# A graph network's normalising: square root, reciprocal and shift done once a step instead of once a group

## The chip, the cores and the metric

The kernel runs on one core of a Trainium2 chip. The metric is the device time of one execution in microseconds (us), and the median of several runs. The core's engines are TensorE (PE, matmuls), VectorE (DVE), ScalarE (ACT), GpSimd (POOL) and SyncE (SP). They run their own instruction streams in order and meet only at semaphores. DMAs are issued from inside the streams of ACT, SP and POOL.

## What is computed

50,000 nodes with 128 features each and 25,000 edges. Three graph convolutions, a residual and a layer norm, then a typed graph convolution, a second residual and a second layer norm:

```python
def conv(h, i):                                  # i = 0, 1, 2
    msg = h[src] * edge_weight[:, None]
    agg = segment_sum(msg, dst, N)
    return agg @ W_rel[i] + b_rel[i] + h @ W_root[i]
h = relu(conv(x, 0)); h = relu(conv(h, 1)); h = conv(h, 2)
x = layernorm(x + h)                             # first norm
msg = sum over g of (type group == g) * (x[src] @ W[g] + b[g])
out = segment_sum(msg, dst, N) / max(deg, 1)
x = layernorm(x + relu(out))                     # second norm
```

`layernorm(z)` is `(z - mean) / sqrt(var + 1e-5)` over the 128 features of a node. All is float32.

## The kernel before, in words

**Tiling.** The nodes are cut into tiles of 128. Four tiles make a group (`NG = 4`), 98 groups in all (`NGP`). Two groups make a step, 49 steps in all (`STEPS`). The four passes over the nodes are `l = 0, 1, 2` (the convolutions) and `l = 3` (the typed one, `l == LAYERS`). Only `l = 2` (the third convolution with the first norm) and `l = 3` (with the second norm) normalise, and this text calls them stage 2 and stage 3. In the profiled execution stage 2 runs from about 727 us to 1038 us and stage 3 from about 1041 us to the end.

**Order of the work.** Each engine walks over the steps `m` with `walk(engine, step, edge)`: a few steps written out, a hardware loop whose body is four steps (`BODY`), more written out, another such loop, and the rest written out. Each step has two halves, `b = 0` and `b = 1`, and in half `b` of step `m` the group is `g = 2m + b`. An engine works at a group some places behind: `g.plus(-2)` is the group of two halves ago. The order inside a half is the order of the calls in `step`, which is written by hand; no engine changes it, and an engine whose next instruction waits does nothing of what stands behind it.

**A half of stage 2.** PE: the node product of the group (`nodes`, L1235 and L1244), then transposes back of the group before (`transposes_back`, L1269). DVE: the sum with the residual (`rows_out`, L969), the placement matrices for PE (`placement`, L924, three instructions), statistics (`statistics`, L982, one `bn_stats` a tile), reciprocal (L1001), mean and variance (`moments`, L993, one `bn_aggr` a tile), shift = -mean * rstd (`shift`, L1010). ACT: the square root (`deviation`, L1437), the convolution's bias from PSUM (`features`, L1400), DMA issues, then `normalise` (L1454, one activation a tile).

**A half of stage 3.** PE: node products (L1248), edge transposes (L1189), typed edge products (L1212, L1214). DVE: `residual` (L1028), `take_grade` twice (L950), the second waiting for the first, with the reciprocal between them, `placement` (L915), `statistics`, `shift`, `moments`. ACT: square root, `edge_copy` (L1352) in half 1, `normalise`, `scale_rows` (L1364), and DMA issues.

**Kept and spilled steps.** The normalised rows of steps 0 to 25 of stage 2 stay in SBUF (`kept`), those of the later steps go out to HBM only. So steps 26 to 48 of stage 2 also load their features with a DMA on ACT's queue (`load_features`, L1417), and in stage 3 only those steps load a residual (`load_residual`, L1428). In stage 2 every step loads one. `store` (L1467) writes a step's rows out.

**Chains of the norm before.** All is done by group: `moments` of group q (DVE, half h) sets `s_var`; the square root of q stands first in ACT's half h+1; the reciprocal and the shift of q are in DVE's half h+1; `normalise` of q is in ACT's half h+2.

Of the kernel before, what the change touches and what calls it, by code (L numbers as in the profile page):

```python
# [55 lines left out]
DRAIN = 2  # L56
RES_STEPS = 26
# [165 lines left out]
def gnn_kernel(nc, x, x_t, src, dst, dst_sorted, dst_lanes, dst_rows, dst_runs, etype, weight, w_rel, b_rel, w_root, w_typed, b_typed, out):  # L223
# [14 lines left out]
    with ExitStack() as ctx:  # L238
# [68 lines left out]
        ln_stats = sb("ln_stats", [P, 4, NG, 6])  # L307
        ln_mv = sb("ln_mv", [P, 4, NG, 2])
        ln_std = sb("ln_std", [P, 4, NG])
        ln_rstd = sb("ln_rstd", [P, 4, NG])  # L310
        ln_shift = sb("ln_shift", [P, 4, NG])
# [412 lines left out]
        def _(dve):  # L724
# [164 lines left out]
            def fast():  # L889
# [83 lines left out]
                def statistics(l, g):  # L973
# [4 lines left out]
                    b = g.slot(4)  # L978
                    dve.wait_ge(s_lnsum, nth(q))
                    dve.wait_ge(s_rows, nth(l * NGP + g.n, 4))  # L980
                    for j in range(NG):
                        op = dve.bn_stats(ln_stats[:, b, j, :], pre[:, step_of(g).slot(4), NG * g.slot(2) + j, :])  # L982
                    op.then_inc(s_ln, 1)

                def moments(l, g):
# [3 lines left out]
                    b = g.slot(4)  # L989
                    dve.wait_ge(s_ln, (l - LAYERS + 1) * NGP + g.n + 1)  # L990
                    dve.sem_inc(s_idle, 1)
                    for j in range(NG):
                        op = dve.bn_aggr(ln_mv[:, b, j, :], ln_stats[:, b, j, :])  # L993
                    op.then_inc(s_var, 1)

                def inverse_deviation(l, g):

                    if g.outside(NGP):
                        return
                    dve.wait_ge(s_lnstd, (l - LAYERS + 1) * NGP + g.n + 1)  # L1000
                    dve.reciprocal(ln_rstd[:, g.slot(4), :], ln_std[:, g.slot(4), :]).then_inc(s_rstd, 1)  # L1001

                def shift(l, g):

                    if g.outside(NGP):
                        return
                    q = (l - LAYERS + 1) * NGP + g.n
                    b = g.slot(4)
                    dve.wait_ge(s_rstd, q + 1)
# [59 lines left out]
                for l in range(LAYERS + 1):  # L1069
# [23 lines left out]
                    def step(m):  # L1093
# [3 lines left out]
                        for b, tiles in enumerate(HALVES):  # L1097
# [480 lines left out]
```

## Time and profile before

| | |
|---|---|
| Time, median of 3 runs | 1440.5 us (1438.33 to 1440.65) |
| The profiled execution's own time | 1439.92 us |
| Its span | 1437.8 us |
| DVE busy | 993.9 us (69%) |
| PE busy | 1197.0 us (83%) |
| ACT busy | 727.2 us (51%) |
| Square roots (L1437) | 196, 57.7 us |
| Reciprocals (L1001) | 196, 32.1 us |
| Shifts (L1010) | 196, 27.1 us |
| Mean granted TensorE clock | 0.947 of full speed |

The busy shares are means over stages that differ. The difference between span and time is 2.1 us. An engine's row in a timeline starts when the engine begins with the instruction, and the next may begin a little before the last one's end. ACTq is ACT's instruction stream issuing a DMA; while it does, nothing behind it in that stream is started.

### The profile page before, as it was taken

The page shows a single profiled execution, that of the slowest core. Times are in us where ns is not written, and L with a number is a line of the kernel's source. Part 1 is how long each engine was busy: PE and PEld are TensorE (multiplying, and loading weights), DVE is VectorE, ACT ScalarE, POOL GpSimd, SP SyncE. Part 2 cuts the span into 40 slices and gives each one's busy share as a digit, 9 for nine tenths or more (in the row PEclk, how much of TensorE's full clock was granted, in tenths as well). Part 3 has the DMA queues.
Part 4 walks back from the last instruction along what each step waited for, and adds up shares of the span by engine and source line. Part 5 has one row for each costly group of instructions (what it writes and reads, how often), then busy time and mean ns, then how long its engine had stood idle before and what let it go on. Part 6 is the DMA issues. An engine that isn't in the chain of part 4 may idle for free.

```text
span 1437.8 us, 33496 instructions
## 1 busy us (share of the span) xinstructions
PE 1197.0 (83%) x6476; PEld 862.4 (60%) x6476; DVE 993.9 (69%) x3893; ACT 727.2 (51%) x1674; POOL 837.3 (58%) x1153
## 2 busy tenths in 40 slices
PE   0699999999759999888478887777579999999995
PEld 0588888878548887666355555455335555555554
DVE  2466665655646555454369998888617999999997
ACT  0244443222114443222048887777724777777777
POOL 5776666552077777651377766662076666666620
PEclk9899999999969999999789999999869999999995
DMA  3599999999858889999779999999535776789986
GB/s 71 174 305 308 302 307 310 362 360 347 299 164 275 282 276 320 384 376 371 261 235 343 327 353 356 363 373 372 208 85 158 213 213 210 212 275 287 286 283 207
DMA packets 293064, 403.11 MB, mean 280 GB/s; under 512 B 43478, under 2 KB 202838, under 8 KB 292970
## 3 DMA queue, kind: packets, MB, share of 16 engines
q10 hardware_dynamic: 87120, 266.66, 50.2%
q1 hardware_dynamic: 180538, 83.68, 21.7%
q0 software_dynamic: 25312, 51.78, 13.2%
q8 instruction: 28, 0.46, 0.1%
q14 instruction: 66, 0.54, 0.1%
HBM read 222.78 MB, written 179.16 MB: 280 GB/s over the span
## 4 chain that ended last, share of the span: by engine, by line
PE 31%; DMA 18%; DVE 18%; issue 13%; ACT 6%; SPq 3%; ACTq 3%; POOL 3%; DVEq 1%; POOLq 0%
PE ps_node L1244 8%; PE ps_node L1235 8%; PE ps_pair L1267 7%; DVE ln_stats L982 6%; DMA feat_t<-spill 5%; DMA win<-plain_rows 3%; DMA win<-edge_rows 3%; ACT kept L1454 3%; DVE ps_pair L950 3%; DVE ln_mv L993 3%; DMA plain_rows<-gather_ring 2%; POOL gather_ring L640 2%; ACT rows L1454 2%; PE ps_pair L1212 2%; DMA edge_rows<-edge_out 2%
## 5 line engine op out<-in xcount | busy, mean ns | idle before, releaser
L640 POOL DMA_INDIRECT gather_ring<-h,src_ring x588 | 566.5, 963 | 226.6 <-issue 145.3
L1244 PEld LDWEIGHTS ps_node<-place,win 128*128 128x128 f32 x1764 | 287.4, 194 | 216.6 <-issue 183.4
L1244 PE MATMUL ps_node<-place,win 128*128 128x171 f32 (+1 forms) x1764 | 316.2, 315 | 57.7 <-DMA win<-plain_rows 55.1
L1400 ACT ACTIVATE next_t<-ps_node,rel_bt 128x512 f32<-128x512 f32 x294 | 199.7, 679 | 241.5 <-PE ps_node L1244 205.9
L924 DVE TENSOR_SCALAR place<-iota_row,window_node,window_weight 128x171 f32<-128x171 f32 (+1 forms) x882 | 282.0, 374 | 0.4
L963 DVE COPY rows<-ps_pair 128x512 f32<-128x512 f32 x196 | 135.3, 690 | 173.5 <-PE ps_pair L1267 169.8
L1454 ACT ACTIVATE rows<-resid,ln_shift,ln_rstd 128x128 f32<-128x128 f32 x576 | 235.8, 481 | 20.9 <-issue 20.8
L1235 PE MATMUL ps_node<-feat_t,root_w 128*128 128x512 f32 x380 | 202.4, 615 | 46.4 <-DMA feat_t<-spill 43.7
L640 POOL DMA_INDIRECT gather_ring<-in_x,src_ring x196 | 187.1, 955 | 71.2 <-issue 54.9
L1267 PE MATMUL ps_pair<-rel_w,next_t 128*128 128x128 f32 x1568 | 207.8, 276 | 3.1 <-ACT next_t L1400 3.1
L1267 PEld LDWEIGHTS ps_pair<-rel_w,next_t 128*128 128x128 f32 x1568 | 197.6, 192 | 3.6 <-ACT next_t L1400 3.4
L1212 PE MATMUL ps_pair<-typed_w,edge_t 128*128 128x384 f32 x392 | 174.1, 526 | 0.0
L982 DVE BATCH_NORM_STATS2 ln_stats<-resid 128x6 f32<-128x128 f32 x784 | 169.1, 277 | 0.1
L1395 ACT ACTIVATE kept<-ps_node,rel_bt 128x512 f32 (+1 forms) x104 | 71.5, 687 | 192.1 <-PE ps_node L1244 155.3
L1248 PE MATMUL ps_node<-win,place 112*128 112x128 f32 x784 | 121.5, 302 | 26.6 <-DVE place L915 26.6
L627 POOL COPY src_ring<-src_tab 128x4 int32 (+1 forms) x196 | 42.5, 217 | 156.3 <-DMA h<-rows 136.2
L1248 PEld LDWEIGHTS ps_node<-win,place 112*128 112x128 f32 x784 | 102.5, 204 | 47.7 <-DVE place L915 28.2
L950 DVE COPY_PREDICATED ps_pair<-taken,ps_pair 128x256 f32<-128x256 int32 x196 | 83.2, 425 | 50.6 <-PE ps_pair L1214 41.3
L1437 ACT ACTIVATE ln_std<-ln_mv,eps_col 128x4 f32<-128x4 f32 x196 | 57.7, 295 | 114.0 <-DVE ln_mv L993 99.6
L1235 PE MATMUL ps_node<-kept,root_w 128*128 (+1 forms) x208 | 110.3, 613 | 0.8 <-issue 0.8
L969 DVE TENSOR_TENSOR resid<-ps_pair,resid 128x512 f32<-128x512 f32 x98 | 67.2, 685 | 50.2 <-PE ps_pair L1269 46.4
L1352 ACT ACTIVATE edge_t<-ps_edge_t 128x512 f32<-128x512 f32 x98 | 58.4, 597 | 70.4 <-PE ps_edge_t L1189 44.5
(111 smaller groups left out, 1132.7 us busy)
## 6 DMA issues: line engine op xcount, KB each, us to landing
h<-rows ACTq DMA_DIRECT2D x121, 512.0 KB
win<-plain_rows SPq DMA_DIRECT2D x588, 64.0 KB
edge_rows<-edge_out ACTq DMA_DIRECT2D x98, 264.0 KB
feat_t<-in_x_t ACTq DMA_DIRECT2D x49, 512.0 KB
plain_rows<-gather_ring ACTq DMA_DIRECT2D x98, 256.0 KB
resid<-in_x ACTq DMA_DIRECT2D x49, 512.0 KB
out_x<-rows ACTq DMA_DIRECT2D x49, 512.0 KB
spill<-next_t ACTq DMA_DIRECT2D x46, 512.0 KB
```

The lines of the kernel that those rows point to most:

```text
L640: pool.indirect_dma_start(out=gather_ring[:, k.slot(4), j, 0:D], out_offset=None, in_=h_tabs[l][:, :], in_offset=bass.IndirectOffsetOnAxis ...
L924: op = dve.tensor_scalar(place[:, at, lo:hi], iota_row[:, 0:hi - lo], window_node[:, col], window_weight[:, col], ALU.is_equal, ALU.mult)
L950: dve.copy_predicated(typed_rows(h, 0), mask, typed_rows(h, t)).then_inc(s_second if t == 1 else s_third, 1)
L963: dve.tensor_copy(rows[:, m_slot, half, :], ps_rows[g.slot(2)][:, :].rearrange("p (j d) -> p j d", j=NG)).then_inc(s_rows, 1)
L982: op = dve.bn_stats(ln_stats[:, b, j, :], pre[:, step_of(g).slot(4), NG * g.slot(2) + j, :])
L1212: pe.matmul(bank, edge_t[:, k.slot(2), j * P:(j + 1) * P], typed_w[:, :, :].rearrange("p a b -> p (a b)"), start=True, stop=False)
L1235: pe.matmul(bank[:, :], root_w[:, l, :], feats_g, start=True, stop=False)
L1244: op = pe.matmul(bank[:, lo:hi], rows_j[:, 0:D], place_j, start=False, stop=(j == kind.count - 1))
L1248: op = pe.matmul(bank[:, j * D:(j + 1) * D], place_j, rows_j[:, 0:D], start=True, stop=True)
L1267: op = pe.matmul(to, of, rel_w[:, l + 1, :], start=True, stop=True)
L1400: act.activation(next_t[:, g.slot(4), :], ps_node[b][:, :], func, bias=rel_bt[:, l:l + 1]).then_inc(s_next, 1)
L1454: op = act.activation(to, pre[:, m.slot(4), NG * g.slot(2) + j, :], ACT.Identity, bias=ln_shift[:, b, j:j + 1], scale=ln_rstd[:, b, j:j + 1])
```

## The change

The square root, the reciprocal and the shift of a step's two groups are each one instruction over eight columns, once a step (196 of each become 98). They need `moments` of both groups, so `normalise` goes from `g.plus(-4)` to `g.plus(-5)`, and ACT's walk in stages 2 and 3 has one more step at the end (`NORM_DRAIN = 3`).

On ACT, half 0 of stages 2 and 3 is now: `features` (stage 2), `load_features`, `normalise`, `load_residual`, `store`, `scale_rows` (stage 3), the square root. Half 1: `features`, edge work, `normalise`, `scale_rows`. Before, the square root stood first in both halves, the residual's load ahead of `normalise`, and the store at the end of half 1.

On DVE, in stage 2 the shift is ahead of `statistics` in half 1, and the reciprocal between `statistics` and `moments` in half 0. In stage 3, what stood between the two `take_grade` was the reciprocal; now it is one of the four `bn_stats` in half 0 and the shift in half 1, and the reciprocal is between `statistics` and `moments` in half 0. `statistics` has one more `sem_inc` on DVE's own stream. The removed call of `first_edges_out` did nothing at that place. The rings of statistics hold 8 groups instead of 4.

```diff
@@ DVE, step (stage 2)
                                 placement(l, g.plus(1))
+                                if b:
+                                    shift(l, m.plus(-2))
                                 statistics(l, g.plus(-2))
-                                inverse_deviation(l, g.plus(-3))
-                                if not b and not passes_edges(l):
-                                    first_edges_out(l, k)
+                                if not b:
+                                    inverse_deviation(l, m.plus(-2))
                                 moments(l, g.plus(-2))
-                                shift(l, g.plus(-3))
                                 continue
@@ DVE, step (stage 3)
                                 take_grade(of[0], 1, of[1])
-                            inverse_deviation(l, g.plus(-3))
+                            if b:
+                                shift(l, m.plus(-2))
+                            else:
+                                statistics(l, g.plus(-2), range(1))
                             if not graded_ahead:
                                 take_grade(of[0], 2, of[1])
                             placement(l, g.plus(1))
-                            statistics(l, g.plus(-2))
-                            shift(l, g.plus(-3))
+                            statistics(l, g.plus(-2), range(NG) if b else range(1, NG))
+                            if not b:
+                                inverse_deviation(l, m.plus(-2))
                             moments(l, g.plus(-2))
@@ ACT, the square root
-                    act.wait_ge(s_var, q + 1)
-                    act.activation(ln_std[:, g.slot(4), :], ln_mv[:, g.slot(4), :, 1], ACT.Sqrt,
+                    act.wait_ge(s_var, 2 * ((l - LAYERS + 1) * STEPS + m.n + 1))
+                    act.activation(ln_std[:, m.slot(4), :], ln_mv[:, m.slot(4), :, 1], ACT.Sqrt,
@@ ACT, normalise
-                    act.wait_ge(s_shift, q + 1)
+                    act.wait_ge(s_shift, (l - LAYERS + 1) * STEPS + m.n + 1)
@@ ACT, step
-                            deviation(l, g.plus(-3))
                             if l < LAYERS:
                                 features(l, g.plus(-1))
@@
-                                if not (l < LAYERS and isinstance(m.n, int) and m.n == 0):
-                                    load_residual(l, m.plus(1))
                             if b:
                                 if l < LAYERS:
                                     write_edges(l, m.plus(lead(l)))
                                 if not passes_edges(l):
                                     edge_copy(l, m.plus(lead(l) + 1))
-                            normalise(l, g.plus(-4))
+                            normalise(l, g.plus(-5))
+                            if not b and l >= LAYERS - 1:
+                                if not (l < LAYERS and isinstance(m.n, int) and m.n == 0):
+                                    load_residual(l, m.plus(1))
+                                store(l, m.plus(-3))
                             if not (isinstance(m.n, int) and m.n == 0 and b == 0):
                                 scale_rows(l, m.plus(lead(l) if b else lead(l) - 1), 1 - b)
-                            if b and l >= LAYERS - 1:
-                                store(l, m.plus(-2))
                             if not b:
+                                deviation(l, m.plus(-2))
                                 spill_step(l, m.plus(-1))
@@
-                    walk(act, step)
+                    walk(act, step, NORM_DRAIN if l >= LAYERS - 1 else DRAIN)
```

## Rows read from the trace of the kernel before

**Rows 1.** Engines' busy time in four stretches: stage 2 kept, spilled; stage 3 kept, spilled.

```profile
744.00:883.00 139.00, 116.61 (x580) 79.03 (x579) 132.96 (x668) 116.97 (x290) 102.34 (x129) 1.00 1.02 340
889.00:1029.00 140.00, 105.82 (x504) 75.93 (x504) 116.34 (x581) 102.72 (x252) 59.03 (x73) 0.94 0.99 352
1103.00:1249.00 146.00, 135.79 (x650) 76.39 (x649) 137.37 (x565) 106.20 (x301) 96.42 (x141) 1.00 0.71 211
1256.00:1404.00 148.00, 138.19 (x656) 77.79 (x655) 139.81 (x587) 111.91 (x314) 78.00 (x121) 0.99 0.91 281
```

**Rows 2.** The same stretches, L969 and L1028 alone: one instruction a half step.

```profile
744.00:883.00 139.00, 32.81 (x48) 1.00 1.02 340
889.00:1029.00 140.00, 28.78 (x42) 0.94 0.99 352
...
1103.00:1249.00 146.00, 27.92 (x41) 1.00 0.71 211
1256.00:1404.00 148.00, 27.98 (x42) 0.99 0.91 281
```

**Rows 3.** Waits of DVE from 744 to 883 us, of PE from 889 to 1029 us.

```profile
DVE resid L969 <- PE ps_pair L1269: 1.8, 2, 1.1
...
PE ps_node L1235 <- DMA feat_t<-spill: 31.5, 17, 3.6
```

**Rows 4.** Timeline of DVE, one half of stage 2, kept.

```profile
863.35 0.68 DVE L969 TENSOR_TENSOR resid<-ps_pair,resid 128x512 f32<-128x512 f32 x1
863.95 0.91 DVE L924 TENSOR_SCALAR place<-iota_row,window_node,window_weight 128x171 f32<-128x171 f32 x3
864.78 0.86 DVE L982 BATCH_NORM_STATS2 ln_stats<-resid 128x6 f32<-128x128 f32 x4
865.57 0.15 DVE L1001 RECIPROCAL ln_rstd<-ln_std 128x4 f32<-128x4 f32 x1
865.79 0.38 DVE L993 BATCH_NORM_AGGREGATE ln_mv<-ln_stats 128x2 f32<-128x6 f32 x4
866.08 0.13 DVE L1010 SCALAR_TENSOR_TENSOR ln_shift<-ln_mv,ln_rstd 128x4 f32<-128x4 f32 x1
866.13 0.68 DVE L969 TENSOR_TENSOR resid<-ps_pair,resid 128x512 f32<-128x512 f32 x1
```

**Rows 5.** Timeline of ACT and its queue, stage 2, kept, steps written out.

```profile
864.15 1.64 ACT L1454 ACTIVATE kept<-resid,ln_shift,ln_rstd 128x128 f32<-128x128 f32 x4
865.82 0.35 ACTq L1467 DMA_DIRECT2D h<-kept  x1
866.22 0.30 ACT L1437 ACTIVATE ln_std<-ln_mv,eps_col 128x4 f32<-128x4 f32 x1 [0.42 <-DVE ln_mv L993]
866.35 0.37 ACTq L1428 DMA_DIRECT2D resid<-in_x  x1
866.42 0.67 ACT L1400 ACTIVATE next_t<-ps_node,rel_bt 128x512 f32<-128x512 f32 x1
866.99 1.64 ACT L1454 ACTIVATE kept<-resid,ln_shift,ln_rstd 128x128 f32<-128x128 f32 x4
```

**Rows 6.** The same inside the hardware loop, and the register work of L1428.

```profile
853.06 1.65 ACT L1454 ACTIVATE kept<-resid,ln_shift,ln_rstd 128x128 f32 x4
854.87 0.35 ACTq L1467 DMA_DIRECT2D h<-kept  x1
856.18 1.64 ACT L1454 ACTIVATE kept<-resid,ln_shift,ln_rstd 128x128 f32<-128x128 f32 x4
857.75 0.30 ACT L1437 ACTIVATE ln_std<-ln_mv,eps_col 128x4 f32<-128x4 f32 x1
...
L1428 ACTq FUSED_REGOPS  x32: 37/43/43, 738.9 to 1365.8; - x32
```

**Rows 7.** Timeline of DVE, half 1 of a step of stage 3.

```profile
1205.37 0.69 DVE L1028 SCALAR_TENSOR_TENSOR resid<-ps_node,kept 128x512 f32<-128x512 f32 x1
1206.31 0.17 DVE L1001 RECIPROCAL ln_rstd<-ln_std 128x4 f32<-128x4 f32 x1
1208.36 0.14 DVE L1010 SCALAR_TENSOR_TENSOR ln_shift<-ln_mv,ln_rstd 128x4 f32<-128x4 f32 x1
```

**Rows 8.** Timeline of ACT, stage 3.

```profile
1207.88 0.60 ACT L1364 ACTIVATE edge_out<-ps_pair,share 128x128 f32<-128x128 f32 x2
```

More of the change, by code:

```diff
@@ L56 @@
 DRAIN = 2
+NORM_DRAIN = 3
 RES_STEPS = 26
@@ L306, in gnn_kernel @@
         alike = pre_flat[:, 3 * GD:3 * GD + RUN_COLS]
[L307 to L311, printed above, removed]
+        ln_stats = sb("ln_stats", [P, 8, NG, 6])
+        ln_mv = sb("ln_mv", [P, 4, 2 * NG, 2])
+        ln_std = sb("ln_std", [P, 4, 2 * NG])
+        ln_rstd = sb("ln_rstd", [P, 4, 2 * NG])
+        ln_shift = sb("ln_shift", [P, 4, 2 * NG])
         carved = [0]
@@ L971, in rows_out, with statistics @@
                                           pre[:, m.slot(4), half, :], ALU.add).then_inc(s_lnsum, 1)
-                def statistics(l, g):
+                def statistics(l, g, tiles=range(NG)):
                     if g.outside(NGP):
@@ L977, in statistics @@
                     q = (l - LAYERS + 1) * NGP + g.n
[L978 to L983, printed above, removed]
+                    if tiles[0] == 0:
+                        dve.wait_ge(s_lnsum, nth(q))
+                        dve.wait_ge(s_rows, nth(l * NGP + g.n, 8))
+                        dve.sem_inc(s_idle, 1)
+                    for j in tiles:
+                        op = dve.bn_stats(ln_stats[:, g.slot(8), j, :],
+                                          pre[:, step_of(g).slot(4), NG * g.slot(2) + j, :])
+                    if tiles[-1] == NG - 1:
+                        op.then_inc(s_ln, 1)
                 def moments(l, g):
@@ L992, in moments, with inverse_deviation, shift @@
                     for j in range(NG):
-                        op = dve.bn_aggr(ln_mv[:, b, j, :], ln_stats[:, b, j, :])
+                        op = dve.bn_aggr(ln_mv[:, step_of(g).slot(4), NG * g.slot(2) + j, :], ln_stats[:, g.slot(8), j, :])
                     op.then_inc(s_var, 1)
-                def inverse_deviation(l, g):
-                    if g.outside(NGP):
+                def inverse_deviation(l, m):
+                    if m.outside(STEPS):
                         return
[L1000 to L1005, printed above, removed]
+                    dve.wait_ge(s_lnstd, (l - LAYERS + 1) * STEPS + m.n + 1)
+                    dve.reciprocal(ln_rstd[:, m.slot(4), :], ln_std[:, m.slot(4), :]).then_inc(s_rstd, 1)
+                def shift(l, m):
+                    if m.outside(STEPS):
                         return
-                    q = (l - LAYERS + 1) * NGP + g.n
-                    b = g.slot(4)
-                    dve.wait_ge(s_rstd, q + 1)
+                    b = m.slot(4)
+                    dve.wait_ge(s_rstd, (l - LAYERS + 1) * STEPS + m.n + 1)
                     dve.scalar_tensor_tensor(out=ln_shift[:, b, :], in0=ln_mv[:, b, :, 0], scalar=-1.0,
@@ L1453, in normalise @@
                             to = rows[:, m.slot(2), NG * g.slot(2) + j, :]
-                        op = act.activation(to, pre[:, m.slot(4), NG * g.slot(2) + j, :], ACT.Identity, bias=ln_shift[:, b, j:j + 1],
-                                            scale=ln_rstd[:, b, j:j + 1])
+                        op = act.activation(to, pre[:, m.slot(4), NG * g.slot(2) + j, :], ACT.Identity, bias=ln_shift[:, m.slot(4), NG * g.slot(2) + j:NG * g.slot(2) + j + 1],
+                                            scale=ln_rstd[:, m.slot(4), NG * g.slot(2) + j:NG * g.slot(2) + j + 1])
                     op.then_inc(s_rows, 1)
```

8 lines of the change are left out of this document (2 added, 6 removed).

## The prediction

> **What bounds the kernel now.** I read the windows by stage first, then the count of one instruction per half in the same windows, then the waits, then the timelines of DVE and ACT in each stage. The change touches stages 2 and 3 alone.
>
> In the kept part of stage 2 DVE is busy 132.96 of 139 us and waits for PE 1.8 us in all; in stage 3 it is busy 137.37 of 146 us and 139.81 of 148 us [rows 1, 3]. So DVE sets the pace in those three stretches. In the spilled part of stage 2 DVE is busy 83%, the DMA engines 99%, and PE waits 31.5 us for features coming back from HBM: there the transfers set it [rows 1, 3]. ACT is busy 117 of 139 us in the kept part, and its own DMA issues come on top [rows 1].
>
> A step is two halves, so a step takes 139 / 24 = 5.79 us (stage 2, kept), 140 / 21 = 6.67 us (stage 2, spilled), 146 / 20.5 = 7.12 us (stage 3, kept) and 148 / 21 = 7.05 us (stage 3, spilled) [rows 2].
>
> **Part 1: the DVE instructions that go.** 98 reciprocals and 98 shifts of 0.15 to 0.17 us and 0.13 us. What they cost DVE is not their duration but their slot, from start to next start. The shift's slot in stage 2 is 866.08 to 866.13, 0.05 us. The reciprocal's slot is 865.57 to 865.79, 0.22 us; but the `moments` behind it waits for the last `bn_stats`, which ends at 864.78 + 0.86 = 865.64, so 0.07 us of it is that wait in any case and only at most 0.15 us could go [rows 4]. Bound for stage 2: 0.05 to 0.20 us a step. In stage 3 the piece between the two `take_grade` is filler in both kernels (the second waits for the first), and moving one `bn_stats` there takes its slot, (0.86 - 0.28) / 3 = about 0.20 us, from the statistics behind; the 0.28 is an estimate of the last one's own length from the four that take 0.86 [rows 4]. So DVE alone would save about 0.20 us a step in stage 3. The added `sem_inc` and the eight columns instead of four I take at nothing: DVE's stream runs ahead of the engine, which is still busy with `placement`. The nearest row for the price without that cover is `moments`, with such a call ahead of it, which starts 0.15 us after the statistics end (865.64 to 865.79): 0.15 x 98 = 15 us in stage 3 at most [rows 4]. Sum for DVE if nothing else waits: 49 x 0.05 + 49 x 0.20 = 12 us less, at most 20.
>
> The Trainium skill speaks for this part: "VectorE: DVE Perf Modes", section "Rules for kernel authors", says that in a chain of DVE operations it is their number that should be cut. By it alone the sum would be the 12 to 20 us gain just given.
>
> **Part 2: the new wait, which is what decides.** Follow who waits for whom over one step of stage 2. In half 1 of step m DVE makes the shift of step m-2, behind `rows_out` and `placement`. ACT's `normalise` in the same half needs that shift; behind it on ACT stand, in order, `features` of half 0 of the next step, the second `normalise`, the residual's load, the store, and only then the square root of step m-1. DVE's half 0 of step m+1 needs that square root for its reciprocal, and behind the reciprocal are `moments` and the whole of half 1 with the next shift. That is a closed loop, once round a step, in which DVE and ACT take turns. Before, the square root stood first in ACT's half and the shift it fed was used a half later, so no such loop held anybody: the square root began 0.05 us after `moments` (865.79 + 0.38 = 866.17, then 866.22) [rows 4, 5].
>
> Its length, from DVE's L969 in half 1 to the next:
> - DVE to the shift's new place 1.43 (863.35 to 864.78), the shift 0.13: 1.56 [rows 4]
> - to ACT 0.05 [rows 4, 5]
> - first `normalise` to the next start 1.57 (856.18 to 857.75) [rows 6]
> - `features` to the next start 0.57 (866.42 to 866.99) [rows 5]
> - second `normalise` to its end 1.64, since the residual's load waits for it; 0.03 to the issue [rows 5]
> - the residual's load 0.37, the store 0.35, and 0.05 to the square root [rows 5]
> - the square root 0.30, and back to DVE 0.05, taken like the way over [rows 5]
> - reciprocal to `moments` 0.22, `moments` to the next L969 0.29 [rows 4]
>
> Sum: 1.56 + 0.05 + 1.57 + 0.57 + 1.67 + 0.37 + 0.35 + 0.05 + 0.30 + 0.05 + 0.22 + 0.29 = 7.05 us. Inside the hardware loops, 32 of the 49 steps, ACT computes addresses in registers ahead of an issue: there 0.16 us lie between the end of `normalise` (853.06 + 1.65) and the issue (854.87) instead of 0.03 [rows 6]. That is 0.13 for each of two issues, and I allow as much again for the first `normalise` and the square root: 7.05 to 7.55 us. I take 7.4, nearer to the loop's value since most steps are in one. What is off the loop has room: DVE's other work between its shift and the reciprocal is about 2 x 2.78 - 0.22 - 0.29 - 1.56 = 3.5 us beside 5.0 us of ACT, the 2.78 being 863.35 to 866.13 [rows 4], and ACT's other `features` and its edge issue lie beside DVE's 2.1 us. PE is busy 116.61 / 24 = 4.9 us a step, below all of this [rows 1].
>
> The Trainium skill, "Perfetto Trace Analysis", section "DMA Instruction — HWDGE (DVE, Sync)", says that a DMA's semaphore wait is held in the sequencer, which is free only once the issue is over. By that rule the two issues cost the square root all of their time and not a part of it; the trace agrees, the store at 865.82 coming 0.03 us after the `normalise` it waits for and the square root 0.05 us after the store's end [rows 5].
>
> Stage 2, kept: 24 steps x (7.4 - 5.79) = 39 us more. Stage 2, spilled: the feature load is issued while `features` runs (0.35 of 0.57), so I take 7.45; 21 steps and about 2 at the edges, 23 x (7.45 - 6.67) = 18 us more. The transfers there moved 352 GB/s x 6.67 us = 2.35 MB a step; over 7.45 us that is 315 GB/s, below what they reach, so their stall is covered. If that cover is incomplete it costs up to half of the 31.5 us of before, 15 us.
>
> **Stage 3, the same loop.** To the shift 0.94 + 0.14 = 1.08 [rows 7], to ACT 0.05, `normalise` 1.57, `scale_rows` 0.60 [rows 8], `normalise` 1.67 with the way to the issue, the store 0.35, 0.05, `scale_rows` 0.60, square root 0.30, 0.05: the reciprocal can start at 6.32. DVE on its own gets there after one half, 3.56, and 2.99 - 0.20 = 2.79 of the next: 6.35 [rows 2, 7]. A tie, in the kept part, before any register work on ACT. If it holds, the step loses DVE's 0.20; with 0.3 of register work it gains nothing. I take -0.1 x 25 = -3 us (bounds -5 to +3). In the spilled part the residual's load adds 0.37: 6.69 against about 6.3, a stall of 0.4 against the 0.20 saved: +0.2 x 22 = +4 us (bounds 0 to +10).
>
> **Ends of the stages.** At the end the last step's two `normalise` both wait for one shift, and that shift stands behind the square root, which stands behind the `normalise` of the group before. One `normalise` (1.6) and one store with its way (0.5) and the reciprocal and shift (0.3) more than before, about 2.5 us at the end of stage 2, where the gathers of stage 3 wait for the last store, and again at the end of the kernel: 5 us. The last four steps of stage 3 have no edge work, and the loop there I take at 0.7 us a step, an estimate between stage 3's -0.1 and stage 2's 1.6: 3 us.
>
> **Sum.** 39 + 18 - 3 + 4 + 5 + 3 = 66 us more than 1439.9 us, the profiled execution's own time (its span is 1437.8), which is 0.6 us under the median: **about 1506 us**.
>
> **Rivals.**
> - *The loop binds, but only weakly* (chance 0.08): no register work on it, 7.05 us a step, the transfers' stall not fully replaced, stage 3 down 5 us. 24 x 1.26 + 23 x 0.38 - 5 + 5 = +39, 1479 us. For it: rows 5 show the short gaps. Against it: most steps run in hardware loops.
> - *The loop and late transfers both cost* (0.06): the 15 us of the spilled part come on top, and stage 3 takes its upper bounds (+12): 1533 us. Against it: lower demand on the DMA engines.
> - *DVE's saving is all that shows* (0.04), the other side: 1440 - 12 = 1428 us. This needs ACT's part of the loop (5.0 us from the shift to the reciprocal in stage 2) to be below 5.6 - 2.1 = 3.5 us; that is the point from which it decides. For it: DVE is the busiest engine in three of four stretches, and DVE work is removed there. The skill's rule on the number of DVE operations, named above, gives this outcome.
> - *The change does nothing* (0.03): 1440 us. The stage is DVE-bound through the slots that stay, and the loop is just covered. Same point as above, with the saving eaten by the ends.
>
> My forecast has 0.79. Its own range is 1485 to 1527 (7.2 to 7.6 us a step in stage 2, with stage 3 at its bounds). The range that I give, 1474 to 1532, takes in the weak loop and most of the late transfers, and leaves about 0.12 outside. A difference of over 0.2%, 3 us, can be told from none here. Faster 0.04, same 0.03, slower 0.93.
>
> **What the profile after would show.** If the loop is right: in stage 2 the reciprocal L1001 waits for ACT's square root about 1.5 us each step, as one of the longest waits of the page, where before it hardly waited; ACT's first `normalise` of half 1 waits for the shift; L969 comes in pairs about 7.4 us apart; DVE's busy share in the kept part of stage 2 falls from 96% to about 73%, and the DMA share falls with it. In stage 3 the kept steps take about 7.0 us, the spilled 7.25. Wrong would be: L1001 without a wait in stage 2 (then the ACT part is shorter than I read it), a step of 5.6 us there, or stage 3 changing more than stage 2. The forecast fails as a whole if ACT gets from the shift to the square root in under 3.5 us.

## The result, and the profile after

The changed kernel takes 1513.3 us, the median of four runs (1509.66 to 1518.62), against 1440.4 us of the kernel before (1438.33 to 1440.65): a ratio of 1.0495, 95% interval 1.045 to 1.054. The ratios in this text are estimates over fast runs, which here lie beside a few slower ones of the same kernels, and can differ a little from the quotient of two medians (here 1.0506). Its profiled execution took 1509.68 us, with a span of 1507.7 us. The forecast was 1506 us.

Busy times by stage come first, the view of [rows 1]: stretch, length, PE, PE's weight loads, DVE, ACT and POOL busy with their instruction counts, mean granted clock, share of the DMA engines, GB/s. The stretches are stage 2 kept and spilled, stage 3 kept and spilled.

```profile
749.00:884.00 135.00, 88.32 (x422) 57.90 (x421) 95.70 (x454) 82.91 (x196) 77.03 (x97) 0.99 0.81 256
930.00:1080.00 150.00, 104.16 (x494) 69.12 (x493) 112.80 (x539) 96.51 (x229) 62.28 (x78) 0.99 1.00 335
1174.00:1308.00 134.00, 128.77 (x601) 72.06 (x600) 125.73 (x490) 95.02 (x263) 83.54 (x133) 1.00 0.70 214
1325.00:1465.00 140.00, 129.43 (x593) 71.16 (x592) 123.28 (x484) 93.65 (x258) 72.28 (x110) 1.00 0.88 268
```

In the kept part of stage 2 DVE went from 96% busy [rows 1] to 95.70 / 135 = 71%, and the transfers from 340 to 256 GB/s. No engine is near full there. In stage 3 DVE is busy 94% of the kept part, as before, and 88% of the spilled part, where it was 94% [rows 1].

Where the time went is read from the starts of the residual's sum, one a half step: L969 and L1028 before, L970 and L1030 after. These rows give the count, shortest, median and longest duration in ns, and the first and last start. Before:

```profile
L969 DVE TENSOR_TENSOR resid<-ps_pair,resid x98: 676/683/693, 727.7 to 1031.5; 128x512 f32<-128x512 f32 x98
L1028 DVE SCALAR_TENSOR_TENSOR resid<-ps_node,kept x52: 655/691/693, 1086.1 to 1272.8; 128x512 f32<-128x512 f32 x52
L1028 DVE SCALAR_TENSOR_TENSOR resid<-ps_node,resid x46: 655/680/692, 1276.3 to 1426.9; 128x512 f32<-128x512 f32 x46
```

After:

```profile
L970 DVE TENSOR_TENSOR resid<-ps_pair,resid x98: 655/659/693, 733.3 to 1094.1; 128x512 f32<-128x512 f32 x98
L1030 DVE SCALAR_TENSOR_TENSOR resid<-ps_node,kept x52: 655/692/693, 1147.6 to 1330.7; 128x512 f32<-128x512 f32 x52
L1030 DVE SCALAR_TENSOR_TENSOR resid<-ps_node,resid x46: 656/686/693, 1334.3 to 1493.8; 128x512 f32<-128x512 f32 x46
```

The 53rd sum of stage 2 starts the spilled part, at 883.28 before and 931.84 after. So the difference of the spans, 1507.7 - 1437.8 = 69.9 us, splits into:

| part | before | after | difference | forecast |
|---|---|---|---|---|
| up to stage 2's first sum | 727.7 | 733.3 | +5.6 | 0 |
| stage 2, the 26 kept steps | 155.6 | 198.6 | +43.0 | +39 |
| stage 2, spilled | 148.2 | 162.2 | +14.1 | +18 |
| last sum of stage 2 to first of stage 3 | 54.6 | 53.6 | -1.0 | +2.5 |
| stage 3, kept | 190.2 | 186.6 | -3.6 | -3 |
| stage 3, spilled, with the last steps | 150.6 | 159.5 | +8.9 | +7 |
| after the last sum | 10.95 | 13.9 | +2.95 | +2.5 |

The first line is not the change's: its code lies ahead of everything that the diff touches, and over the kernels below, whichever of the two they start from, that first sum begins anywhere from 724.7 to 735.2.

Three of the waits of the kept part, 749 to 884 us (us in all, times, longest one):

```profile
DVE ln_rstd L1004 <- ACT ln_std L1442: 34.0, 17, 3.3
ACT kept L1457 <- DVE ln_shift L1012: 29.6, 17, 1.9
ACT ln_std L1442 <- issue: 21.2, 17, 1.3
```

In 17 steps DVE's reciprocal waits 2.0 us each for the square root, and ACT's first `normalise` of a step 1.7 us for the shift. Two engines that wait for each other once a step, and neither of them full: that is how a closed loop looks. PE waits too (46.5 us, 35 times, for ACT's `features`), but in that list neither DVE nor ACT waits for PE, so PE is no member of it. One turn in the hardware loop, the loop's members alone:

```profile
854.28 0.20 DVE L1004 RECIPROCAL ln_rstd<-ln_std 128x8 f32<-128x8 f32 x1 [2.11 <-ACT ln_std L1442]
...
854.71 0.66 DVE L970 TENSOR_TENSOR resid<-ps_pair,resid 128x512 f32<-128x512 f32 x1
...
856.11 0.16 DVE L1012 SCALAR_TENSOR_TENSOR ln_shift<-ln_mv,ln_rstd 128x8 f32<-128x8 f32 x1
...
856.49 1.65 ACT L1457 ACTIVATE kept<-resid,ln_shift,ln_rstd 128x128 f32 x4 [1.63 <-DVE ln_shift L1012]
...
858.04 0.67 ACT L1406 ACTIVATE next_t<-ps_node,rel_bt 128x512 f32<-128x512 f32 x1
...
858.61 1.64 ACT L1457 ACTIVATE kept<-resid,ln_shift,ln_rstd 128x128 f32 x4
...
860.41 0.36 ACTq L1434 DMA_DIRECT2D resid<-in_x  x1
861.05 0.35 ACTq L1470 DMA_DIRECT2D h<-kept  x1
861.44 0.30 ACT L1442 ACTIVATE ln_std<-ln_mv,eps_col 128x8 f32<-128x8 f32 x1 [1.19 <-issue]
861.78 0.20 DVE L1004 RECIPROCAL ln_rstd<-ln_std 128x8 f32<-128x8 f32 x1 [1.97 <-ACT ln_std L1442]
...
862.20 0.66 DVE L970 TENSOR_TENSOR resid<-ps_pair,resid 128x512 f32<-128x512 f32 x1
```

862.20 - 854.71 = 7.49 us. Where steps are written out there is no register work on ACT, as late in stage 2:

```profile
1067.79 0.66 DVE L970 TENSOR_TENSOR resid<-ps_pair,resid 128x512 f32<-128x512 f32 x1
...
1069.19 0.17 DVE L1012 SCALAR_TENSOR_TENSOR ln_shift<-ln_mv,ln_rstd 128x8 f32<-128x8 f32 x1
...
1071.52 1.63 ACT L1457 ACTIVATE rows<-resid,ln_shift,ln_rstd 128x128 f32<-128x128 f32 x4
1073.18 0.33 ACTq L1434 DMA_DIRECT2D resid<-in_x  x1
1073.56 0.45 ACTq L1470 DMA_DIRECT2D h<-rows  x1
1074.06 0.30 ACT L1442 ACTIVATE ln_std<-ln_mv,eps_col 128x8 f32<-128x8 f32 x1 [0.91 <-ACT rows L1457]
...
1074.39 0.20 DVE L1004 RECIPROCAL ln_rstd<-ln_std 128x8 f32<-128x8 f32 x1 [1.53 <-ACT ln_std L1442]
...
1074.81 0.66 DVE L970 TENSOR_TENSOR resid<-ps_pair,resid 128x512 f32<-128x512 f32 x1
```

Here a turn is 1074.81 - 1067.79 = 7.02 us, against the 7.05 that the prediction summed without register work. Inside the loop 0.16 us instead of 0.03 lie ahead of the first issue (858.61 + 1.64 to 860.41) and 0.28 instead of 0.05 between the two issues (860.77 to 861.05; 1073.51 to 1073.56).

### The profile page after: what moved, and what is told of

Its sections match the earlier page's. It is cut to its first block, busy times and chain, and to the rows that moved or that the text cites. A ratio compares the mean times of both kernels' runs of the same rounds, so it can differ in the third digit from the quotient of the medians.

```text
span 1507.7 us, 33249 instructions
## 1 busy us (share of the span) xinstructions
PE 1203.6 (80%) x6476; PEld 859.0 (57%) x6476; DVE 982.8 (65%) x3697; ACT 704.3 (47%) x1576; POOL 829.1 (55%) x1153
## 3 DMA queue, kind: packets, MB, share of 16 engines
q1 hardware_dynamic: 180538, 83.68, 20.8%
## 4 chain that ended last, share of the span: by engine, by line
PE 28%; ACT 19%; DMA 13%; issue 12%; DVE 10%; ACTq 6%; POOL 4%; SPq 3%; DVEq 1%; POOLq 0%
ACT rows L1457 10%; PE ps_node L1250 8%; PE ps_node L1241 7%; PE ps_pair L1273 7%; ACT kept L1457 4%; POOL gather_ring L641 3%; ACTq L1470 3%; DVE place L925 2%; DMA win<-edge_rows 2%; DMA feat_t<-spill 2%; DVE ln_mv L996 2%; DMA edge_rows<-edge_out 2%; ACT next_t L1406 2%; DMA feat_t<-in_x_t 2%; ACT edge_out L1370 2%
## 5 line engine op out<-in xcount | busy, mean ns | idle before, releaser
L1241 PE MATMUL ps_node<-feat_t,root_w 128*128 128x512 f32 x380 | 199.0, 605 | 28.6 <-DMA feat_t<-spill 22.7
L984 DVE BATCH_NORM_STATS2 ln_stats<-resid 128x6 f32<-128x128 f32 x784 | 174.0, 279 | 0.4 <-DVE resid L970 0.2
L1275 PE MATMUL ps_pair<-ident,next_t 128*128 128x128 f32 x392 | 65.6, 291 | 106.5 <-ACT next_t L1406 106.3
L1275 PEld LDWEIGHTS ps_pair<-ident,next_t 128*128 128x128 f32 x392 | 42.6, 144 | 130.9 <-issue 47.7
```

The source lines that it names most:

```text
L984: op = dve.bn_stats(ln_stats[:, g.slot(8), j, :], pre[:, step_of(g).slot(4), NG * g.slot(2) + j, :])
L1241: pe.matmul(bank[:, :], root_w[:, l, :], feats_g, start=True, stop=False)
L1275: op = pe.transpose(to, of, ident[:, :])
```

## The experiments

Eleven kernels were run. The table takes the stages of each profiled execution as above; "ratio" is of runs beside the kernel before on the same chip, with its 95% interval. e1 to e4, e6, e7 and e9 start from the changed kernel; e5, e8 and e10 from the one before; e12 takes stage 2 from the kernel before and stage 3 from the changed one. The kernel before, run beside them, had medians of 1444.7 us (beside e1 to e4), 1442.1 (e5 to e8) and 1443.7 (e9, e10, e12). The stages are of one execution each, which can lie at either end of a kernel's runs: e6's is its fastest of ten (1435.4), e9's its slowest of twelve (1448.6).

| kernel | median us | ratio | stage 2 kept | spilled | between | stage 3 kept | spilled |
|---|---|---|---|---|---|---|---|
| before | 1440.4 | | 155.6 | 148.2 | 54.6 | 190.2 | 150.6 |
| changed | 1513.3 | 1.0495 (1.045 to 1.054) | 198.6 | 162.2 | 53.6 | 186.6 | 159.5 |
| e1 | 1472.8 | 1.0181 (1.0108 to 1.0253) | 171.4 | 148.8 | 68.7 | 183.3 | 155.7 |
| e2 | 1465.0 | 1.0152 (1.0072 to 1.0232) | 171.5 | 144.0 | 53.6 | 186.6 | 161.6 |
| e3 | 1465.2 | 1.0118 (1.0043 to 1.0192) | 171.1 | 154.1 | 61.4 | 187.0 | 155.8 |
| e4 | 1475.4 | 1.0195 (1.0123 to 1.0267) | 175.4 | 143.7 | 54.8 | 189.9 | 160.7 |
| e5 | 1585.9 | 1.1003 (1.0935 to 1.107) | 159.2 | 143.0 | 52.3 | 262.8 | 215.0 |
| e6 | 1446.3 | 1.0018 (0.9977 to 1.0059) | 165.7 | 144.4 | 52.9 | 183.3 | 147.3 |
| e7 | 1493.4 | 1.0364 (1.029 to 1.0438) | 180.9 | 164.1 | 56.2 | 187.1 | 160.2 |
| e8 | 1464.8 | 1.0129 (1.0067 to 1.0191) | 166.9 | 152.1 | 59.3 | 192.7 | 154.6 |
| e9 | 1437.1 | 0.9948 (0.9918 to 0.9977) | 158.7 | 152.3 | 64.2 | 184.7 | 148.5 |
| e10 | 1464.1 | 1.015 (1.0091 to 1.0209) | 162.2 | 152.0 | 59.8 | 192.7 | 155.4 |
| e12 | 1441.9 | 0.9978 (0.9946 to 1.0011) | 158.2 | 148.4 | 63.9 | 183.5 | 147.3 |

**e1: take the square root out of the loop.** It stands first in ACT's half 0; what stood between it and `moments` no longer does.

```diff
+                            if not b:
+                                deviation(l, m.plus(-2))
                             if l < LAYERS:
                                 features(l, g.plus(-1))
@@ later in the half
-                                deviation(l, m.plus(-2))
```

> The changed kernel with one line moved: the square root of a step stands first in ACT's half 0, ahead of features, normalise and the two DMA issues, as in the kernel before. Still once a step, normalise still five groups back, the residual's load and the store still behind normalise. Theory (closed loop: shift, normalise, features, normalise, load, store, square root, reciprocal, once round a step): the loop is open, DVE sets the pace, 1425 to 1442 us, and the reciprocal hardly waits. Rival (the cost is in normalising a place later: residual buffers freed and rows stored later, so transfers start late): that is unchanged here, so 1495 to 1515 us.

The time, 1472.8 us, missed both the expectation and its rival. The reciprocal's wait is gone from the list and stage 2 lost 27 us in the kept part and 13 in the spilled. But the kept part stayed 16 us over before, which the loop can't explain. In its place PE waits for windows, the gathered rows that SP loads for it. In 744 to 895 us, first e1, then the kernel before:

```profile
PE ps_node L1250 <- DMA win<-plain_rows: 25.0, 18, 2.6
```

```profile
PE ps_node L1244 <- DMA win<-plain_rows: 8.0, 12, 1.7
```

**e2, e3, e4: shorten the loop by other members.** e2 takes the shift ahead of `rows_out`; e3 puts the two DMA issues behind the square root; e4 moves the reciprocal of stage 2 from half 0 to half 1, ahead of the shift, which gives the square root the time of `moments`, `rows_out` and `placement` more.

```diff
@@ e2, DVE, stage 2
+                                if b:
+                                    shift(l, m.plus(-2))
                                 rows_out(l, g.plus(-2))
                                 placement(l, g.plus(1))
-                                if b:
-                                    shift(l, m.plus(-2))
@@ e3, ACT
                                 deviation(l, m.plus(-2))
+                                if l >= LAYERS - 1:
+                                    if not (l < LAYERS and isinstance(m.n, int) and m.n == 0):
+                                        load_residual(l, m.plus(1))
+                                    store(l, m.plus(-3))
@@ e4, DVE, stage 2
                                 if b:
+                                    inverse_deviation(l, m.plus(-2))
                                     shift(l, m.plus(-2))
                                 statistics(l, g.plus(-2))
-                                if not b:
-                                    inverse_deviation(l, m.plus(-2))
```

> The changed kernel with the shift in stage 2 moved from behind placement to the start of DVE's half 1, ahead of rows_out; stage 3 as it is. Theory of the loop: DVE's 1.43 us from L970 to the shift leave the loop, so a kept step of stage 2 goes from 7.7 to 6.3 us and a spilled one from 7.3 to about 6.7, where the transfers bound it before: 24 x 1.4 + 23 x 0.6 = 47 us less than 1513, 1460 to 1472 us, and the reciprocal's wait falls by about the same. Rival (normalising a place later costs through late buffers and stores): 1.4 us earlier out of a half of 3.8 changes little, 1500 to 1513 us.

> The changed kernel with the residual's load and the store moved behind the square root in half 0 (still behind normalise). Theory of the loop: the two issues with the register work ahead of them, about 1.1 us a step (0.16 + 0.36 + 0.2 + 0.35 in the timeline), leave the loop in stage 2, and about 1.4 in the spilled part of stage 3, where DVE's own 6.9 us then bounds it: 24 x 1.1 + 23 x 0.6 + 22 x 0.7 = 56 us less, 1450 to 1470 us. Rival (late loads and stores cost the time): they are issued later still, so 1513 us or more.

> The changed kernel with the reciprocal in stage 2 moved from DVE's half 0 to half 1, right ahead of the shift; stage 3 as it is. Nothing is issued earlier, one instruction is issued half a step later. Theory of the loop: moments, the next L970 and placement (about 1.9 us) leave the loop, which is then about 5.8 us, at DVE's own pace: a kept step 5.8 to 6.0 us, a spilled one 6.7: 24 x 1.8 + 23 x 0.5 = 55 us less, 1452 to 1468 us, at most small waits ahead of the reciprocal. Rival (late normalising): normalise comes no earlier, 1505 to 1520 us.

Each opens or shortens the loop by one member alone and each takes 23 to 28 us off the kept part, so the loop is shown from four sides. The waits for the square root in 744 to 895 us fell from 38.9 to 12.8 us (e2) and 10.9 (e3). e2 and e3 met their expectations, e4 missed its own (1475.4 us, not 1452 to 1468), as e1 did: the four stop at 171 to 175 us, no matter how the loop is broken. That points to a second limit, the same for all four, and PE's wait for windows is in each list: 25.0, 22.4, 20.8 and 24.0 us in e1 to e4. What they have in common is that the residual's load and the store, 512 KB each, are issued one right behind the other, and the gathered rows of the next windows right behind both. This text calls that the bunch. They also share normalising five groups back, which e6 and e9 keep.

**e5: the same kind of loop in the kernel before.** Its square root goes behind `normalise`, group by group; nothing is done once a step.

```diff
-                            deviation(l, g.plus(-3))
@@ later in the half
                             normalise(l, g.plus(-4))
+                            deviation(l, g.plus(-3))
```

> The kernel before (all per group, issues where they were) with one line moved: the square root behind normalise in ACT's half instead of first. Theory of the loop: the way from shift to shift now runs through one normalise (1.57), the square root (0.30) and DVE's reciprocal, moments and shift (0.7 us), 2.6 us a half, just under DVE's own 2.8, and above it only in the half where the store's issue comes in between: 0 to +0.5 us a step in stage 2, so 1440 to 1458 us, far from the 1513 of the change. Rival (a square root that stands behind normalise is what costs, whatever the length of the way round): 1490 us or more.

The total, 1585.9 us, missed the expectation by far and lies where the rival had it (1490 or more). Stage 2 went as expected (159.2 against 155.6 us), which speaks against that rival there; stage 3 did not: 262.8 us instead of 190.2. There the reciprocal stands between the two `take_grade`, and so ahead of `placement` and of the shift. From the edge copy ahead of one reciprocal to past the next:

```profile
1251.44 0.60 ACT L1352 ACTIVATE edge_t<-ps_edge_t 128x512 f32<-128x512 f32 x1 [1.76 <-PE ps_edge_t L1189]
...
1253.79 0.18 DVE L1001 RECIPROCAL ln_rstd<-ln_std 128x4 f32<-128x4 f32 x1 [1.89 <-ACT ln_std L1437]
...
1255.70 0.15 DVE L1010 SCALAR_TENSOR_TENSOR ln_shift<-ln_mv,ln_rstd 128x4 f32<-128x4 f32 x1
...
1255.98 1.65 ACT L1454 ACTIVATE rows<-resid,ln_shift,ln_rstd 128x128 f32<-128x128 f32 x4 [0.88 <-DVE ln_shift L1010]
...
1257.54 0.28 ACT L1437 ACTIVATE ln_std<-ln_mv,eps_col 128x4 f32<-128x4 f32 x1
...
1259.84 0.14 DVE L1010 SCALAR_TENSOR_TENSOR ln_shift<-ln_mv,ln_rstd 128x4 f32<-128x4 f32 x1
```

Shift to shift is 1259.84 - 1255.70 = 4.14 us, where a half took 190.2 / 52 = 3.66 before. The mean half took 262.8 / 52 = 5.05, for in half 1 a longer way round runs through PE as well: DVE's `placement`, behind the reciprocal, starts at 1248.83; PE's node product waits for it, and its edge transposes stand behind that product; ACT's `edge_copy` waits 1.76 us for those (1251.44), the square root stands behind `edge_copy` and `normalise`, the reciprocal waits 1.89 us for it, and the next `placement` starts at 1254.25, 5.42 us after the first. Over the whole run the reciprocal waits 164.2 us for the square root, 130 times.

I had looked for a loop in stage 2 only. What it shows all the same: the order on the engines makes such a loop, whether the operations are done once a step or once a group.

**e6, e7: undo the bunch, with the square root first.** e6 moves the store to the end of half 1, e7 the residual's load as well.

```diff
@@ e1 as above, and in the half of normalise
                                     load_residual(l, m.plus(1))
-                                store(l, m.plus(-3))
@@ at the end of the half
+                            if b and l >= LAYERS - 1:
+                                store(l, m.plus(-3))
```

> The run with the square root first, with the store moved from half 0 (right behind the residual's load) to the end of half 1, where the kernel before has it. Theory of the bunched issues (1 MB in one go on ACT's queue about 1 us ahead of the 256 KB of plain rows that the next windows wait for; windows late, PE waits 25 us in the kept part of stage 2 instead of 8): the kept step goes from 6.5 to 5.8 to 6.1 us, 1440 to 1458 us. Rival (the rest of the cost comes from normalising later, or from the TensorE clock alone): 1462 to 1475 us.

> The run with the square root first, with both the residual's load and the store moved to the end of half 1: still 1 MB in one go, but behind the issue of the plain rows and most of a half ahead of the next features load, 2.8 us or more ahead of the next plain rows. Theory of the bunched issues: it is their place ahead of the plain rows that costs, so 1430 to 1455 us. Rival (1 MB in one go costs wherever it stands): 1462 to 1475 us. Rival (normalising later): the same, 1462 to 1475 us.

e6 met its expectation and stands level with the kernel before (its kept part is still 10 us longer), and the waits for windows left its list. A new wait took part of their place, `normalise` waiting for the buffer ring that the store of two steps back empties. e7, which puts both transfers behind each other at the end, missed both expectations, the nearer by 18 us: that wait is twice as long, though no wait for windows stands in its list either. e6, then e7, 744 to 895 us:

```profile
ACT kept L1457 <- DMA h<-kept: 20.9, 18, 2.3
```

```profile
ACT kept L1457 <- DMA h<-kept: 43.5, 18, 4.5
```

How much of e7 is this wait and how much the transfers' order was not separated.

**e9: take that wait away where it guards nothing.** The kept groups of stage 2 are written into `kept`, which holds all of them; the ring `rows` isn't used.

```diff
@@ e6, and in normalise
-                    act.wait_ge(s_store[m.slot(2)], 16 * m.uses(2, STEPS, l))
+                    if not (l == LAYERS - 1 and g.kept):
+                        act.wait_ge(s_store[m.slot(2)], 16 * m.uses(2, STEPS, l))
```

> The run with the square root first and the store late, with the wait of normalise for the ring of rows left out where the group is kept (in stage 2 steps 0 to 25 write to the kept tensor, not to the ring, so the wait guards nothing there). In that run ACT waited 20.9 us for earlier stores in the kept part of stage 2. Theory (what is left there is this wait, the store now being issued only one step ahead of it): the kept step goes from 6.2 to 5.8 to 5.9 us, 1430 to 1440 us, at or under the kernel before. Rival (transfers bound the kept part anyway, the wait only stands where another would): no change, 1440 to 1450 us.

1437.1 us, and the one kernel whose interval lies below 1 (0.9918 to 0.9977). It still normalises five groups back and does the three operations once a step, so neither of these alone is what made the change slow. Its gain is small and stands in stage 3 (333 us against 340.8 before); its kept part of stage 2 is still 3 us longer than before, and PE waits 13.3 us for windows there.

**e8, e10: the store behind the residual's load, in the kernel before.** There the two stood close together already, the store first: it is issued at the end of half 1 (865.82), the load 0.18 us behind it (866.35) [rows 5]. e8 issues the store right behind the load instead; e10 also drops the ring's wait as e9 does.

```diff
                                     load_residual(l, m.plus(1))
+                                if l >= LAYERS - 1:
+                                    store(l, m.plus(-3))
@@ at the end of the half
-                            if b and l >= LAYERS - 1:
-                                store(l, m.plus(-2))
```

> The kernel before with the store of step m-3 right behind the residual's load in half 0, ahead of normalise, instead of the store of step m-2 at the end of half 1; all else per group as before, one more step at ACT's end. It adds the bunched issues alone. Theory of the bunched issues: more waits of PE for windows in stage 2, a kept step of 6.1 to 6.5 us instead of 5.8, and 2 to 5 us at the two ends: 1450 to 1470 us. Rival (the remaining cost of the run with the square root first is from the later normalising and the once-a-step instructions): 1438 to 1449 us.

> The kernel before with the store bunched behind the residual's load, and the same wait left out for kept groups: bunching alone, without the store's new lateness for the ring. In the bunched run ACT waited 27.9 us for stores and PE 15.7 us for windows. Theory of the bunched issues (1 MB ahead of the plain rows makes windows late): a kept step of 6.1 us or more, PE waiting 15 us or more for windows, 1452 to 1465 us. Rival (only the wait for the ring cost): a kept step of 5.8 to 5.9 us, 1440 to 1449 us.

With no loop anywhere, e8 is 1.3% slower than the kernel before. The two waits of e8, and the one of e10, 744 to 895 us:

```profile
ACT kept L1454 <- DMA h<-kept: 27.9, 20, 2.8
PE ps_node L1244 <- DMA win<-plain_rows: 15.7, 11, 2.6
```

```profile
PE ps_node L1244 <- DMA win<-plain_rows: 21.6, 19, 2.7
```

Without the ring's wait the kept part falls from 166.9 to 162.2 us, and PE waits longer for windows instead (21.6 us; 8.0 in the kernel before). The medians of e8 and e10 don't differ. So the store's new place costs time without the ring's wait too. But these two runs are no test of the bunch alone, as their expectations take them to be. The kernel before issues the same 1 MB within 0.9 us (865.82 to 866.72) [rows 5], and the gathered rows 2.5 us later; e10 issues it within 1.0 us, and the rows 2.1 us later. New is only that the store comes second. The rows' issue in the kernel before, then e10:

```profile
869.18 0.36 ACTq L1379 DMA_DIRECT2D plain_rows<-gather_ring  x1
```

```profile
858.61 0.36 ACTq L1428 DMA_DIRECT2D resid<-in_x  x1
859.25 0.36 ACTq L1468 DMA_DIRECT2D h<-kept  x1
...
861.72 0.35 ACTq L1379 DMA_DIRECT2D plain_rows<-gather_ring  x1
```

In e1 the rows stand closer:

```profile
854.98 0.36 ACTq L1434 DMA_DIRECT2D resid<-in_x  x1
855.62 0.34 ACTq L1470 DMA_DIRECT2D h<-kept  x1
...
856.44 0.35 ACTq L1385 DMA_DIRECT2D plain_rows<-gather_ring  x1
```

The gathered rows (256 KB), from which SP's window loads read, are written 0.5 us behind 1 MB of others (855.96 to 856.44). In e6 the 512 KB of the residual alone are right ahead of them; its store is issued 4.0 us earlier. How long these transfers took can be worked out from the semaphore updates in the traces, as medians over the kept part, from an issue to its last update, to about 0.1 us:

| kernel | gathered rows | a group's three windows | PE's wait for windows |
|---|---|---|---|
| before | 5.5 | 7.1 | 8.0 |
| changed | 5.7 | 6.2 | none |
| e1 | 7.6 | 7.2 | 25.0 |
| e6 | 5.1 | 5.8 | none |
| e9 | 5.9 | 7.0 | 13.3 |
| e8 | 6.2 | 7.9 | 15.7 |
| e10 | 6.0 | 8.1 | 21.6 |

So in e1 it is the gathered rows that land late, by 2.1 us, and e6 undoes it by moving the store alone: that the bunch delays them at this pace is shown. In the changed kernel, with the same bunch and a step of 7.6 us, they land in 5.7 us and no window is late. In e8 and e10 the rows are later by 0.5 to 0.7 us and the windows by 0.8 to 1.0. Why the store's place behind the load does that, or whether `normalise`, now behind both issues (in e10 ACT waits 15.1 us ahead of it for nothing but issues, 3.5 in the kernel before), has a part in it, stays open. That it is the queue and not the memory that delays them was not separated either.

**e12: once a step in stage 3 only.** Stage 2 is done by group as before, without the idle wait; stage 3 as in e9.

> Stage 2 as in the kernel before (square root, reciprocal, shift per group, normalise four groups back, its issues where they were, without the idle wait for the ring in kept groups), stage 3 once a step with the square root first and the store at the end of half 1. Stage 3 lost 0.2 us a step in the runs of that form: 7.23 to 7.01 and 7.09 to 6.92, 8 us. Theory (the once-a-step form pays where DVE sets the pace, in stage 3, and only there): 1430 to 1437 us, 0.4 to 0.8% under the kernel before on the same chip. Rival (stage 3's saving is lost at the end or to the transfers): 1438 to 1444 us.

Stage 3 came out as expected, 330.8 us against 340.8 before. The total, 1441.9 us, lies in the rival's range and (0.9978, 0.9946 to 1.0011) can't be told from no change; whether it differs from e9 stays open.

## Why the prediction was right, and where it missed

**The mechanism** was right: DVE and ACT in a closed loop once a step, in stage 2 above all. Before, the square root began as soon as `moments` was done [rows 4, 5]; after, DVE waits 2.0 us a step for it (forecast 1.5), is busy 71% (forecast 73%), and ACT waits for the shift. e1 to e4 show the loop.

**The way round.** Written-out steps: 7.02 us against 7.05. That is nearer than its terms: from the first issue to the square root it is 0.88 (1073.18 to 1074.06) where the sum had 0.37 + 0.35 + 0.05 = 0.77, and from the reciprocal to the next L970 0.42 (1074.39 to 1074.81) where it had 0.51. The 24 kept steps, most of them in the hardware loop, took 7.60 us on average, (924.7 - 742.4) / 24 of the starts of L970, against 7.4. The allowance for register work was the mis-sized term: 0.13 for each of two issues had been read from one gap, that ahead of a single store [rows 6]. Between two issues it is 0.23 more than in written-out steps, and the way from the shift to `normalise` took 0.22 (856.27 to 856.49) against 0.05. That makes +43.0 instead of +39.

The Trainium skill, "Perfetto Trace Analysis", section "DMA Instruction — HWDGE (DVE, Sync)", has the sequencer held until a DMA's issue is over; by that rule the trace agrees again, the square root starting 0.04 us after the second issue (861.40 to 861.44).

**Spilled part of stage 2:** +14.1 instead of +18. I took one value, 7.45, for all of it; the mean is 162.2 / 22.5 = 7.21, since it holds written-out steps of 7.02 too. The transfers' stall was mostly covered, as forecast: at 335 GB/s they still kept the DMA engines 100% busy, but DVE's wait was for ACT's square root, 33.0 us in 20 times from 930 to 1080 us, and PE waited 8.8 us for features where it had waited 31.5.

**Stage 3.** Kept -3.6, forecast -3. Spilled: +8.9 with the last steps, against +4 and +3. The last ten sums take 1493.8 - 1469.9 = 23.9 against 22.8 us, +1.2 and not +3; so the steps ahead of them take +7.7, not +4. Here too the register work at two issues in the hardware loop was missed:

```profile
1383.41 1.64 ACT L1457 ACTIVATE rows<-resid,ln_shift,ln_rstd 128x128 f32<-128x128 f32 x4
...
1385.21 0.37 ACTq L1434 DMA_DIRECT2D resid<-h  x1
...
1385.82 0.37 ACTq L1470 DMA_DIRECT2D out_x<-rows  x1
...
1386.51 0.63 ACT L1370 ACTIVATE edge_out<-ps_pair,share 128x128 f32<-128x128 f32 x2 [1.46 <-issue]
```

0.16 us ahead of the load, 0.24 between the issues and 0.32 behind them are 0.72, where the sum had 0.03, nothing and 0.05.

**Ends.** After the last sum +2.95, forecast +2.5. At the end of stage 2 -1.0 where +2.5 was forecast; the time between the stages lies from 52.3 to 68.7 us over the kernels here, so this term can't be judged from one execution.

**Part 1, DVE's saving.** It is real where no loop holds DVE: stage 3 takes 190.2 + 150.6 = 340.8 us before and 183.3 + 147.3 = 330.6 in e6, 10.2 / 49 = 0.21 us a step, forecast 0.20; e9 and e12 take 333 and 331. The Trainium skill, "VectorE: DVE Perf Modes", section "Rules for kernel authors", wants fewer operations in a chain; that stage of e6 agrees with it (10 us less), the kernel as changed doesn't (1.0495).

**The total** is nearer than its parts. Without the start, which is not the change's, the difference is 64.3 us against 66, and the parts miss by +4.0, -3.9, -3.5, -0.6, +1.9 and +0.5: that they cancel is luck.

**What the prediction did not see** is the second cost, hidden under the first: the bunch of two transfers right ahead of the gathered rows. I had read the load's new place only as an issue time on ACT. In the changed kernel PE is paced by the loop and no wait for windows stands in the list of its kept part, so the total was met without it. Undoing the loop brought it out, at 16 us over the kept part of before, and undoing that the ring's wait. All three have to be mended before the change pays. Of the rivals, the weak loop was refuted for the hardware-loop steps and right for the written-out ones; DVE's saving alone needed 3.5 us on ACT, which has 861.74 - 856.49 = 5.25. The rival in which the change does nothing needed the same. The outer case, late transfers on top, had 15 us for them in the spilled part, which didn't come; of its other half, stage 3's upper bound of +10 for the spilled part, +7.7 did.

## What to carry to other kernels

Before doing small operations once for a larger unit, walk from each result through both engines' orders back to itself and sum it: if that way round exceeds the busiest engine's step, it is the new step, and the fewer instructions buy nothing. Do it for every stage whose order differs. In a hardware loop, count each gap beside a DMA issue from its own row. And once the longest wait is removed, expect the next: what it hid can only be seen by removing it.

## What was not expected of the hardware

TensorE's clock between stages 2 and 3 differs between executions. The views are windows of 31 us from the end of stage 2 on, before and then e1:

```profile
1034.00:1065.00 31.00, 12.83 (x28) 5.50 (x29) 2.06 (x6) 6.39 (x16) 19.02 (x31) 0.51 0.22 72
1065.00:1096.00 31.00, 29.06 (x104) 13.08 (x103) 13.80 (x35) 8.65 (x26) 24.57 (x38) 0.94 0.52 141
```

```profile
1053.00:1084.00 31.00, 9.23 (x19) 3.76 (x19) 2.60 (x12) 8.38 (x21) 15.82 (x25) 0.51 0.24 81
1084.00:1115.00 31.00, 31.00 (x59) 11.36 (x58) 6.01 (x14) 6.77 (x18) 18.07 (x29) 0.50 0.37 104
```

In both the clock is near 1.2 GHz while PE waits for the stage's first gathered features (20.9 and 23.0 us of these windows). Before, it is 0.94 of 2.4 GHz in the next 31 us; in e1 it stays at half for another 31, though PE is busy in all of them. It differs between the other kernels too: after stage 2 the granted clock is at half for 24 us in e6 and for 51 us in e9, whose code differs only in the wait of the kept steps. The time between the stages goes with it: 54.6 us before and 68.7 in e1, 52.9 in e6 and 64.2 in e9. I can't say what decides how long it stays; single executions differ by some 10 us with it, more than e9's gain, which rests on 12 runs for that reason.
